# Attention and routed experts on one core: normalised tokens kept as fp16 high and low halves from the prologue on, both halves of the sorted tokens transposed in fp16, and the row of maxima loaded at another place

**Profile.** How to read it: one execution, slowest core, us unless ns; L and a number is a source line. 1 busy time by engine, 2 the same in 40 slices (tenths; PEclk the granted TensorE clock), 3 DMA queues, 4 the chain that set the end, 5 groups by cost and what they waited for, 6 DMA issues and landing times.

```text
span 496.9 us, 15095 instructions
## 1 busy us (share of the span) xinstructions
PE 453.0 (91%) x4992; PEld 320.0 (64%) x4992; DVE 415.4 (84%) x883; ACT 345.8 (70%) x861; POOL 377.4 (76%) x399
## 2 busy tenths in 40 slices
PE   1768879999989899988999999997999999999996
PEld 1456445666646556567999989984666657656654
DVE  5997986888899998876888887885798898898985
ACT  3686465787677778767777777756687577767774
POOL 4754387888988988836777777766798988988973
PEclk9975799999999999999999999999999999999999
DMA  8992924466665788688887888835365656756522
GB/s 223 353 241 92 275 71 92 102 144 117 173 180 118 202 226 254 168 259 224 241 272 245 275 264 259 265 104 103 91 142 131 146 115 143 148 128 117 112 81 86
DMA packets 82826, 86.74 MB, mean 175 GB/s; under 512 B 10608, under 2 KB 66384, under 8 KB 82768
## 3 DMA queue, kind: packets, MB, share of 16 engines
q1 hardware_dynamic: 78672, 77.60, 57.7%
q0 software_dynamic: 4096, 8.40, 7.2%
HBM read 38.61 MB, written 22.04 MB: 122 GB/s over the span
## 4 chain that ended last, share of the span: by engine, by line
PE 35%; POOL 22%; issue 16%; DVE 15%; DMA 4%; ACT 4%; SPq 3%; POOLq 1%; ACTq 0%; DVEq 0%
POOL padd L611 12%; PE psum L1275 7%; PE psum L1310 7%; PE psum L1294 6%; DVE negm L1012 5%; POOL xsort L629 5%; POOL padd L664 4%; PE psum L1352 4%; PE psum L1325 3%; DMA stk<-mT 3%; PE psum L1223 2%; PE psum L1224 2%; PE psum L1225 2%; DVE split L936 2%; SPq L325 2%
## 5 line engine op out<-in xcount | busy, mean ns | idle before, releaser
L746 ACT ACTIVATE prob<-psum 128x512 f32<-128x512 f32 x256 | 150.1, 593 | 91.8 <-PE psum L1294 91.0
L1012 DVE TENSOR_REDUCE negm<-psum 128x2 f16<-128x512 f32 x256 | 170.4, 682 | 42.3 <-PE psum L1275 41.3
L664 POOL TENSOR_TENSOR padd<-prob 128x512 f32<-128x512 f32 x104 | 126.2, 1214 | 34.7 <-ACT prob L746 28.4
L1275 PE MATMUL psum<-stk 96*128 96x256 f16 x512 | 101.8, 282 | 11.8 <-DVE negm L1012 11.5
L611 POOL TENSOR_TENSOR padd<-xTl,padd 128x512 f16<-128x512 f32 x71 | 82.2, 1158 | 34.3 <-DVE padd L1122 34.3
L1294 PE MATMUL psum<-stk 97*128 97x256 f16 x512 | 97.7, 275 | 5.2 <-DMA stk<-mT 2.8
L816 ACT ACTIVATE xTl<-psum,xn_all 128x128 f32<-128x128 f32 x284 | 80.8, 368 | 29.7 <-POOL padd L611 20.2
L629 POOL DMA_INDIRECT xsort<-xn_all,pos x64 | 69.5, 1086 | 14.1 <-issue 13.3
L1275 PEld LDWEIGHTS psum<-stk 96*128 96x128 f16 x512 | 42.5, 99 | 53.0 <-DVE negm L1012 27.7
L644 POOL DMA_INDIRECT xn_all<-ysort,pos x64 | 65.7, 1027 | 13.0 <-issue 6.3
L1310 PE MATMUL psum<-prob,vt 128*32 128x256 f32 x1024 | 69.6, 390 | 0.0
(11 more groups left out here) (166 smaller groups left out, 881.6 us busy)
## 6 DMA issues: line engine op xcount, KB each, us to landing
stk<-split SPq DMA_DIRECT2D x192, 128.0 KB
xn_all<-wsplit SPq DMA_DIRECT2D x71, 258.0 KB, 4.6
xsort<-oT SPq DMA_DIRECT2D x9, 512.0 KB, 4.4
xTh<-xsort SPq DMA_DIRECT2D x18, 256.0 KB, 4.5
ysort<-xTh SPq DMA_DIRECT2D x18, 256.0 KB, 4.3
out<-acc SPq DMA_DIRECT2D x15, 256.0 KB
acc<-x SPq DMA_DIRECT2D x3, 1024.0 KB, 8.9
xn_all<-W SPq DMA_DIRECT2D x12, 256.0 KB, 3.9
```

What stands on the lines that cost most here:

```text
L664: nc.gpsimd.tensor_tensor(padd[:, bb, hs], prob[:, bb, hs, 0, :], prob[:, bb, hs, 1, :], ALU.add).then_inc(pool_add, 1)
L746: nc.scalar.activation(prob[:, bb, h, :, :].rearrange("p a c -> p (a c)"), bank[st_bank(u, n)], ACT.Exp, scale=SCALE).then_inc(act_exp, 1)
L1012: V.tensor_reduce(negm[:, k % 2, col:col + 2], bank[n % 2].rearrange("p (a c) -> p a c", a=2), AX.X, ALU.max, negate=True).then_inc(dve_ma ...
L1275: ins = mm(bank[n % 2][:, qc * T:(qc + 1) * T], stk[0:96, s, 1, h, t0 + qc * P:t0 + (qc + 1) * P], stk[0:96, s, 0, h, t0:t0 + T], start=Tr ...
```

**Old kernel.**

| what | value |
|---|---|
| time, median of 3 | 498.61 us (497.72 to 499.25) |
| time of the profiled execution | 498.71 us |
| its span in the profile | 496.9 us |
| PE busy | 453.0 us (91%) |
| DVE busy | 415.4 us (84%) |
| POOL busy | 377.4 us (76%) |
| ACT busy | 345.8 us (70%) |
| granted TensorE clock, mean | 0.968 |

**Task.**

```python
xn  = layernorm(x)                      # x: (32, 256, 128) f32, 8192 tokens
# attention, 8 heads of 32, KV through a latent of 64
q = xn @ Wq.T;  kv = xn @ Wkv_down.T;  k = kv @ Wk_up.T;  v = kv @ Wv_up.T
attn = softmax(q k^T / sqrt(32)) @ v @ Wo.T
# one of 8 experts per token, chosen by floor(xn . wr + br) mod 8
y = relu(xn @ W1[e] + b1[e]) @ W2[e] + b2[e]      # 128 -> 512 -> 128
out = x + attn + y
```

**Patch.** The normalised tokens go to `xn16`, which holds for each chunk a high and a low fp16 half, as many bytes as before. A superblock is normalised in f32 at a passing place, ScalarE casts its high half, and its low half is subtracted in SBUF, on VectorE for six of the 16 superblocks and on GpSimd for ten. TensorE transposes both halves in fp16, and one copy (ScalarE for odd superblocks, VectorE for even ones) brings both to `xT`. The rows scattered and loaded in the expert phase are such pairs of halves: each tile has two fp16 transpositions, one copy, and no subtraction. The hidden values have three buffers in place of two, and the loop on GpSimd is unrolled by 12 in place of 4. The load of the row of maxima is issued between the query parts and the key parts of the stack.

```diff
@@ -41,6 +41,7 @@
     NT = NC + E
     NTC = NT - 1
     NB = 7
+    LO_DVE = (0, 3, 6, 9, 12, 15)
     NZ = NT // 8
     W1E = 2 * F + 8
     WE = W1E + 2 * F
@@ -53,7 +54,7 @@
     x_rows = x.rearrange("b t d -> (b t) d")
     out_rows = out.rearrange("b t d -> (b t) d")
 
-    xsort = nc.dram_tensor("xsort", (NT * P, D), F32).ap()
+    xsort = nc.dram_tensor("xsort", (NT * P, 2 * D), F16).ap()
     ysort = nc.dram_tensor("ysort", (NT * P, D), F32).ap()
     wsplit = nc.dram_tensor("wsplit", (E, P, WE // 2), F32).ap()
 
@@ -66,11 +67,12 @@
 
 
         acc = sb("acc", [P, NC, D], F32)
-        xn_all = sb("xn_all", [P, NC, D], F32)
-        wf32 = xn_all[:, :, :].rearrange("p c d -> p (c d)")
-        wf = wf32.bitcast(F16)
-        xTh = sb("xTh", [D, NTOK], F16)
-        xTl = sb("xTl", [D, NTOK], F16)
+        xn16 = sb("xn16", [P, NC, 2, D], F16)
+        wf = xn16[:, :, :, :].rearrange("p c s d -> p (c s d)")
+        wf32 = wf.bitcast(F32)
+        xn32 = wf32.rearrange("p (c d) -> p c d", d=D)
+        xT = sb("xT", [D, NC, 2, P], F16)
+        xTf = xT[:, :, :, :].rearrange("p c s t -> p (c s t)")
 
 
         stk = sb("stk", [P, 4, 2, HG, SB], F16)
@@ -135,14 +137,13 @@
         upto = route[:, 144:144 + E + 1]
         posf = route[:, 96:160]
         pre = [route[:, 169:181], route[:, 130:142]]
-        cmp = xTh[:, 0:1408].bitcast(F32).rearrange("p (t e) -> p t e", e=E)
-
-
-        xs = xTh[:, 0:2048].bitcast(F32).rearrange("p (a n) -> p a n", a=8)
-        ys = xTh[:, 2048:4096].bitcast(F32).rearrange("p (a n) -> p a n", a=8)
-        h32 = xTl[:, 0:2048].bitcast(F32).rearrange("p (a n) -> p a n", a=2)
-        fTh = xTl[:, 2048:2560].rearrange("p (a n) -> p a n", a=4)
-        fTl = xTl[:, 2560:3072].rearrange("p (a n) -> p a n", a=4)
+        cmp = xTf[:, 0:1408].bitcast(F32).rearrange("p (t e) -> p t e", e=E)
+
+
+        xs = xTf[:, 0:2048].rearrange("p (a n) -> p a n", a=8)
+        ys = xTf[:, 2048:4096].bitcast(F32).rearrange("p (a n) -> p a n", a=8)
+        h32 = xTf[:, 5120:8192].bitcast(F32).rearrange("p (a n) -> p a n", a=3)
+        fT = xTf[:, 4096:5120].rearrange("p (a n) -> p a n", a=4)
         hh, hl = (padd_f[:, 1024 * i:1024 * (i + 1)].bitcast(F16).rearrange("p (a n) -> p a n", a=4) for i in range(2))
 
         w2 = wf[:, 0:E * 2 * F]
@@ -254,6 +256,33 @@
         def unit_of(it, k):
             return it * UPI + k
 
+        def xn_of(s):
+
+            if s < NSB - 4:
+                return xn32[:, NC - 16 + 4 * (s % 4):NC - 12 + 4 * (s % 4), :]
+            return vt[:, 1, 2 * (s % 2):2 * (s % 2) + 2, :].rearrange("p a (b d) -> p (a b) d", d=D)
+
+        def wait_low(engine, s):
+
+            if s in LO_DVE:
+                engine.wait_ge(dve_lo, LO_DVE.index(s) + 1)
+            else:
+                engine.wait_ge(pool_lo, sum(i not in LO_DVE for i in range(s + 1)))
+
+        def wait_xT(engine, s):
+            engine.wait_ge(act_xT if s % 2 else dve_xT, s // 2 + 1)
+
+        def wait_home(engine, s):
+
+            if 4 <= s < NSB - 4:
+                wait_low(engine, s - 4)
+            if s >= NSB - 2:
+                wait_low(engine, s - 2)
+
+        def low_of(op, s, done):
+            hi, lo = (xn16[:, 4 * s:4 * s + 4, i, :] for i in range(2))
+            op(lo, xn_of(s), hi, ALU.subtract).then_inc(done, 1)
+
         def four_banks(u, n):
             return isinstance(u, int) and 8 * u + n >= 8 * NU - 12
 
@@ -318,7 +347,7 @@
                 sp.wait_ge(act_mT, w + 1)
                 sp.dma_start(stk[96:97, k % 4, 1, :, :], mT[0:16, :]).then_inc(sp_mrow, 16)
 
-            def load_stack(v, k, k_first=False):
+            def load_stack(v, k, k_first=False, between=None):
 
 
                 def part(row, side, src):
@@ -344,6 +373,8 @@
                     q_parts()
                 sp.wait_ge(dve_ql, v + 1)
                 part(32, 1, 3)
+                if between is not None:
+                    between()
                 if not k_first:
                     k_parts()
                     sp.wait_ge(dve_kl, v + 1)
@@ -393,8 +424,8 @@
                     if half == 0 and u == NU // 2 - 1:
                         first_tiles()
                     if not (last and k >= 1):
-                        load_stack(u + 3, k + 3)
-                    if not (last and k == 3):
+                        load_stack(u + 3, k + 3, between=lambda: load_max(u + 1, k + 1))
+                    elif not (last and k == 3):
                         load_max(u + 1, k + 1)
                     if stores:
                         store_out(s, chunk, row)
@@ -526,10 +557,18 @@
 
             def norm(s):
                 pool.wait_ge(dve_ln, s // 4 + 1)
-                for ch in (4 * s + 2, 4 * s + 3):
-                    ins = nc.gpsimd.tensor_scalar(xn_all[:, ch, :], acc[:, ch, :], lnb[:, 3, ch:ch + 1],
+                wait_home(pool, s)
+                for i in (2, 3):
+                    ch = 4 * s + i
+                    ins = nc.gpsimd.tensor_scalar(xn_of(s)[:, i, :], acc[:, ch, :], lnb[:, 3, ch:ch + 1],
                                                   lnb[:, 4, ch:ch + 1], ALU.mult, ALU.add)
                 ins.then_inc(pool_xn, 1)
+
+            def low(s):
+
+                if s not in LO_DVE:
+                    pool.wait_ge(act_hi, s + 1)
+                    low_of(nc.gpsimd.tensor_tensor, s, pool_lo)
 
             def variance(q):
 
@@ -568,14 +607,20 @@
                 step(nc.gpsimd.tensor_copy(b2s[32:32 + E, :], b2_f[32:32 + E]))
                 step(nc.gpsimd.tensor_tensor(b2s[32:32 + E, :], b2_f[32:32 + E], b2s[32:32 + E, :], ALU.subtract))
 
-            for s in range(4):
-                norm(s)
+            norm(0)
+            norm(1)
+            norm(2)
+            low(1)
+            norm(3)
+            low(2)
             router_weights()
             biases()
             for s in range(4, NSB):
-                if s in (8, 12):
-                    variance(s // 4)
                 norm(s)
+                if s in (7, 11):
+                    variance((s + 1) // 4)
+                low(s - 1)
+            low(NSB - 1)
             step(nc.gpsimd.memset(sel[:], 0.0))
             for base in (0, -32):
                 step(nc.gpsimd.affine_select(out=sel[:], in_=sel[:], compare_op=ALU.not_equal, fill=WS,
@@ -608,15 +653,16 @@
             def hidden_low(t, k):
 
                 pool.wait_ge(dve_hh, t + 1)
-                nc.gpsimd.tensor_tensor(hl[:, k, :], h32[:, k % 2, :], hh[:, k, :], ALU.subtract).then_inc(pool_hl, 1)
+                nc.gpsimd.tensor_tensor(hl[:, k % 4, :], h32[:, k % 3, :], hh[:, k % 4, :], ALU.subtract
+                                        ).then_inc(pool_hl, 1)
 
             def hidden_lows():
 
-                with pool.Fori(0, NTC // 4) as it:
-                    for k in range(4):
-                        hidden_low(it * 4 + k, k)
-                for t in range(NTC // 4 * 4, NTC):
-                    hidden_low(t, t % 4)
+                with pool.Fori(0, NTC // 12) as it:
+                    for k in range(12):
+                        hidden_low(it * 12 + k, k)
+                for t in range(NTC // 12 * 12, NTC):
+                    hidden_low(t, t)
 
 
 
@@ -628,7 +674,7 @@
                     pool.wait_ge(pool_scat[g % 2], 128 * (g // 2))
                 nc.gpsimd.indirect_dma_start(
                     out=xsort, out_offset=bass.IndirectOffsetOnAxis(ap=pos[:, j:j + 1], axis=0),
-                    in_=xn_all[:, j, :], in_offset=None).then_inc(pool_scat[g % 2], 16)
+                    in_=wf[:, j * 2 * D:(j + 1) * 2 * D], in_offset=None).then_inc(pool_scat[g % 2], 16)
 
             def scatters_at(u):
 
@@ -689,15 +735,26 @@
 
             def norm(s):
 
-                for ch in (4 * s, 4 * s + 1):
-                    ins = nc.scalar.activation(xn_all[:, ch, :], acc[:, ch, :], ACT.Identity,
+                wait_home(act, s)
+                for i in (0, 1):
+                    ch = 4 * s + i
+                    ins = nc.scalar.activation(xn_of(s)[:, i, :], acc[:, ch, :], ACT.Identity,
                                                scale=lnb[:, 3, ch:ch + 1], bias=lnb[:, 4, ch:ch + 1])
                 ins.then_inc(act_xn, 1)
 
             def evac(s):
 
                 act.wait_ge(pe_xT, s + 1)
-                nc.scalar.activation(xTh[:, s * SB:(s + 1) * SB], bank[2 + s % 3], ACT.Copy).then_inc(act_xTh, 1)
+                nc.scalar.activation(xTf[:, s * 2 * SB:(s + 1) * 2 * SB], bank[2 + s % 3].bitcast(F16), ACT.Copy
+                                     ).then_inc(act_xT, 1)
+
+            def high(s):
+
+                act.wait_ge(act_xn, s + 1)
+                act.wait_ge(pool_xn, s + 1)
+                if s >= NSB - 4:
+                    wait_low(act, s - 4)
+                nc.scalar.activation(xn16[:, 4 * s:4 * s + 4, 0, :], xn_of(s), ACT.Copy).then_inc(act_hi, 1)
 
             def expert_weights(e):
 
@@ -808,20 +865,24 @@
             def hidden_out(t):
 
```

(134 more changed lines are left out.)

**Effect.** Run time went up by 1.9%.

The changed kernel takes 506.95 us, median of 4 (506.26 to 508.88), beside 498.93 us for the kernel before, median of 4 (497.72 to 499.63). The ratio is 1.0186, with a 95% interval of 1.0146 to 1.0226: it is slower by about 8 us. The profiled execution of the changed kernel has a span of 507.0 us, 10.1 us more than that of before. It was the longest of the changed kernel's four (508.88 us), so it differs by a little more than the medians do.

A forecast was written before the change was run, and what follows sets the result against it. In the expert phase TensorE, close to full and tied with a ring of three engines, was taken to bound the gain. 498.6 - 2.5 (experts) - 1 (prologue) - 1 (maxima row) = 494.1 us, range 489.5 to 499.5.

The forecast's parts named there:

- the shorter turn and the fuller GpSimd nearly cancel: Prologue: low half leaves the way between transposition and scores, GpSimd gets 11.6 us more; 1 us gained, give or take 3.
- The strongest way to a slower kernel: Prologue: GpSimd falls behind and transpositions wait for low halves; 5 us lost, 1.5 gained elsewhere, 502 us; slower: chance 0.12.
- The expert phase, 2.5 us gained: Expert phase: third hidden buffer and one VectorE subtraction fewer save 0.02 to 0.06 us a tile, 1.5 to 4 us over 71.
- the ring through ScalarE, VectorE and GpSimd: Expert phase: rectifiers, cast and low half wait in a loop, two tiles in flight, about 1.5 us a tile.
- two fp16 transpositions cost about what one f32 did: Expert phase, TensorE: f32 transposition 275 ns, fp16 matmul 219, 56 ns more being about one further 128-column pass; bounds the gain.
- The maxima row, 1 us gained: Attention units: maxima row issued before the key parts shortens a wait of only 2.8 us in all; 1 us gained.
- The bytes scattered: Scatter of token rows: moves as many bytes as before; no term in the sum.

The follow-up runs named there:

- the kernel before with the ten spare subtractions: Kernel before plus ten GpSimd subtractions of 128x512 into a buffer nothing reads, variances moved as in the changed kernel: 500.65 us, ratio 1.0101.

**Why the prediction was wrong.**

**The main cause.** The change made the prologue 12.5 us longer, up to the load of the first unit's row of maxima (issued at 48.02 us before and at 60.51 after), and the last unit's row still comes 10.0 us later. Splitting before the transposition puts a ScalarE cast and a subtraction in front of each of 16 transpositions, on programs that already wait for each other. TensorE's transpositions waited 12.6 us for low halves after the first, where they had waited 0.7 for anything. Two parts were measured. The new work of two engines alone (ten 1.16 us subtractions on GpSimd, sixteen 0.6 us casts on ScalarE, put into the kernel before with nobody waiting for them) moved this first row by 4.5 us and the time by 1.0%. Changes of order and of the subtracting engine alone, with all of the change's operations left in (cast ahead of an older copy, subtractions on VectorE, folded-weight matmuls ahead of two waiting transpositions), brought it back by 5.2 us, and the time from 1.9% to 0.9% over before. The 2.8 us that neither covers were not isolated. The two parts come from different kernels, so that they add up is an assumption. The kernel before with only its prologue changed, or only its expert phase, was not run.

**The step that failed: "the shorter turn and the fuller GpSimd nearly cancel", 1 us gained.** It weighed GpSimd's busy time against its idle time (11.6 us of new work against 14.9 busy and 8.9 idle), and took the low half's leaving the way after the transposition as a gain. It did not sum ScalarE's casts at all, 9.9 us, though ScalarE is nearly full in a turn of the changed kernel (4.52 of 4.65 us). It did not follow the order: what had been split behind the transposition, where it held up no other transposition, now stands ahead of it. A turn of two superblocks, from one copy of ScalarE's to the next but one superblock's, took 4.65 us in place of 3.70, and from ScalarE's copy of superblock 1 to that of superblock 15 it was 38.7 us in place of 30.4. It also took the copies of pairs as twice as long on both engines. On VectorE they took 674 ns where the subtraction had taken 680, on ScalarE 1018 where the copy had taken 596; that error would have made the forecast too slow, not too fast.

**The strongest way to a slower kernel** was named as GpSimd falling behind, at 502 us. The place was right and so was the wait: 8.4 of the 12.6 us were waits for low halves of GpSimd's. Its size was not (12.5 us lost, not 5), and GpSimd's load was not the whole cause, as GpSimd had itself waited 7.1 us for ScalarE's casts ahead of these subtractions. GpSimd was the busiest engine of 40 to 60 us (16.2 of 20 us, the others 12.7 to 13.4), yet with eight of its ten subtractions given to VectorE the first row moved 0.45 us and the kernel took 507.3 us. The Trainium skill (Perfetto Trace Analysis, Identifying the Most-Contended Engine) says to find the engine with the highest occupancy and to optimise it first. In this stretch that would have led to GpSimd, and moving its work to VectorE brought no time. The same page goes on (Optimization Strategy) to look for the gaps on an engine and for the semaphore each waits on, and that reading, from TensorE's waits for low halves back to ScalarE's casts, leads to the cause here.

**The expert phase, 2.5 us gained.** The direction of the steady part was right, its size was not. A tile takes 1.516 us (244.01 to 344.04 us for 66 tiles) where it took 1.529 (230.23 to 331.13), so 0.9 us in all. The forecast said that a third hidden buffer opens the ring through ScalarE, VectorE and GpSimd. ScalarE indeed no longer waits for GpSimd, but a tighter ring of two took its place: a cast of VectorE's that starts while GpSimd subtracts ends only about 0.28 us after the subtraction does, and GpSimd's next subtraction waits for that cast, so 1.16 + 0.36 = 1.52 us a tile remain. Nearly all of GpSimd's subtractions follow each other at 1.51 to 1.53 us, in both kernels. That two fp16 transpositions cost about what one f32 did was right: in the prologue eight fp16 ones take 0.61 to 1.06 us, where four f32 ones took 0.60 to 1.06. And the phase's start lost 2.8 us (first rectifier to that of the fifth tile: 6.46 us before, 9.30 after), by a wait for weights. The chain of waits of the changed kernel there:

```profile
...
by line: DMA xn<-wsplit 21.5%; PE psum L1505 16.5%; PE psum L1506 10.5%; PE psum L1488 9.9%; PE psum L1489 9.8%; PE psum L1490 9.6%; SPq L354 6.0%; PE psum L1476 5.7%; PE psum L1509 5.1%; PE psum L1507 2.6%; SPq L394 1.8%; issue 1.6%; SPq L
...
233.15 0.60 SPq L354
233.85 0.53 SPq L394
234.48 6.45 DMA xn<-wsplit
241.09 0.28 PE psum L1505
...
```

The key parts of the stack (L354), which had been issued ahead of the maxima row, are now issued after it, and the last second-layer weights (L394) behind them, 2.7 us after the maxima row where it had been 0.7, and they land 6.45 us later. The five measured kernels with this order all have such a wait, of 2.1 to 3.6 us, and the three with the old order have 0.2 us at most (in one of the five the profile puts the wait down to GpSimd). All five carry the rest of the change too, so the order alone was not tested.

**The maxima row, 1 us gained.** The wait that was to go did go, 2.8 us in the page. In units 1 to 16, which hold next to none of it, the distance between the kernels stays at 11.2 to 11.4 us. But 1.8 us of it stood in the first unit after the experts. That unit, from ScalarE's copy of its maxima to the next copy, in the kernel before, in the kernel before with the ten spare subtractions, and in the changed kernel:

```profile
...
338.94:351.81 12.87, 11.01 (x98) 6.08 (x96) 7.26 (x14) 6.87 (x15) 9.72 (x10) 0.87 0.58 117
...
```

```profile
...
340.49:351.69 11.20, 9.40 (x98) 5.55 (x96) 7.18 (x14) 6.75 (x15) 9.70 (x10) 1.00 0.58 116
...
```

```profile
...
352.62:361.87 9.25, 9.23 (x98) 5.62 (x96) 6.97 (x14) 6.76 (x16) 8.55 (x9) 1.00 0.56 131
...
```

The first two load the row at the old place. The second and the third both ran at a granted clock of 1.00, and there the new place goes with 1.95 us less. The other 1.7 us to the kernel before go with its clock of 0.87. In all five measured kernels with the new place this unit takes 9.2 to 9.3 us. So the forecast gain is there, though the new order alone was not run, and the 2.8 us lost at the start of the experts, where weights come late, take it away again.

**The bytes scattered** were said to cost nothing new, and GpSimd's 64 scatters took 69.4 us in place of 69.5.

**What to carry to other kernels.**

Moving work from behind a step to ahead of it is not neutral even where each engine has idle time enough on the average of the stage: write down one full turn, through every engine's program in order, with its durations, for the kernel before and after, and compare the turns rather than the busy shares. Sum the new work of every engine, the quiet one too. When a long loss has no single full engine, put the new work alone into the old kernel and change the order alone in the new one: the two numbers give a first split of work and waiting. And take as a mark between two kernels an operation whose place in its program the change has not moved.

**What the runs showed of the hardware.**

A VectorE cast of 128x512 f32 to fp16, both in SBUF, takes 415 ns at its shortest and 1393 at its longest, as this row of the changed kernel shows (minimum, median, maximum in ns):

```profile
...
L1185 DVE CAST padd<-xT x71: 415/957/1393, 235.9 to 345.3; 128x512 f16<-128x512 f32 x71
...
```

The timelines of the two kernels show what lengthens it, first before, then after:

```profile
...
270.04 1.16 POOL L611 TENSOR_TENSOR padd<-xTl,padd 128x512 f16<-128x512 f32 x1 [0.36 <-DVE padd L1122]
...
270.95 0.53 DVE L1122 CAST padd<-xTl 128x512 f16<-128x512 f32 x1
...
271.56 1.16 POOL L611 TENSOR_TENSOR padd<-xTl,padd 128x512 f16<-128x512 f32 x1 [0.36 <-DVE padd L1122]
...
```

```profile
...
294.94 1.16 POOL L656 TENSOR_TENSOR padd<-xT,padd 128x512 f16<-128x512 f32 x1 [0.36 <-DVE padd L1185]
...
295.34 1.04 DVE L1185 CAST padd<-xT 128x512 f16<-128x512 f32 x1
...
296.46 1.16 POOL L656 TENSOR_TENSOR padd<-xT,padd 128x512 f16<-128x512 f32 x1 [0.36 <-DVE padd L1185]
...
```

Before, the cast began 0.91 us after GpSimd's subtraction and ended at 271.48 us, 0.28 us after that had ended (271.20). After, it began 0.40 us after it, and again ended 0.28 us after its end (296.38 and 296.10): it had taken 1.04 us, of which 0.76 were the rest of the subtraction. The same holds for every such pair: 65 casts of the kernel before and 68 of the changed one started while a subtraction ran, 0.04 to 1.10 us into it, and all ended 0.27 to 0.36 us after it. The nine that started with no subtraction running took 0.41 to 0.43 us. So the cast gets little done while GpSimd works. The Trainium skill (SBUF — State Buffer, SBUF: two separate sides) says that the port pair that VectorE and GpSimd share is an exclusive lock, and that whichever starts first, a GpSimd operation or a VectorE operation in a mode of two ports or with two inputs in SBUF, holds it for the whole instruction while the other fully blocks. The traces agree with that in the direction seen here, where GpSimd starts first; that this cast runs in such a mode no run shows by itself. So an earlier start of the cast, which the change gave, did not bring an earlier end.
